# Attention weights the values of two key tiles in a row

## The diff under test

The weighting of key tiles is no longer done at the head of every step, one tile each, but at the head of every odd step, two tiles in a row. The tiles weighted at the odd step n are n - 3 and n - 2. The copy of the finished output of a pair moves, on ScalarE, from ahead of the second exponential of step 1 to ahead of the fourth.

```diff
-                        if kt == LAG - 1 and b == 1 and s:
+                        if kt == LAG - 1 and b == QB - 1 and s:
                             take_out(s - 1)
...
             for s in range(PAIRS):
                 for step in range(TPB):
                     of, at = searched(s, step)
-                    if s or step >= LAG:
-                        before = TPB * s + step - LAG
-                        weigh_values(before // TPB, before % TPB)
+
+                    if step % 2 and (s or step > LAG):
+                        for before in (TPB * s + step - LAG - 1, TPB * s + step - LAG):
+                            weigh_values(before // TPB, before % TPB)
                     if step == OUT_STEP and s:
                         turn_out(s - 1)
                     key_scores(s, step, 0)
```

## The computation

```python
Q, K, V = (proj(Wq, bq), proj(Wk, bk), proj(Wv, bv))
logits = jnp.einsum('bhqd,bhkd->bhqk', Q, K) / scale
logits = logits * scale_matrix
attn = jax.nn.softmax(logits, axis=-1)
out = jnp.einsum('bhqk,bhkd->bhqd', attn, V) * (1.0 + yellow * eps_adaptive)
```

## Where the time went without the edit

| | |
|---|---|
| time, median of 3 | 3633.74 us (3630.57 to 3641.79) |
| the profiled execution | 3638.36 us, span 3636.6 us |
| PE busy | 3363.2 us (92%) |
| PEld (weight loads) busy | 2174.6 us (60%) |
| DVE busy | 2246.4 us (62%) |
| ACT busy | 1740.8 us (48%) |
| DVE reductions L511, 1024 of them | 1207.8 us busy, 161.3 us idle before them |
| ACT exponentials L497, 2048 of them | 1064.7 us busy, 353.8 us idle before them |

### One profiled run, no edit

The page is one execution under the profiler, slowest core; times in us unless marked ns, Lnnn a source line. Parts: engine busy times, 40 slices in busy tenths (PEclk is TensorE's granted clock), DMA queues, the critical chain, the costliest instruction groups (busy, mean ns, idle before and its releaser), DMA issues. The chain is left out here.

```text
span 3636.6 us, 53672 instructions
## 1 busy us (share of the span) xinstructions
PE 3363.2 (92%) x20436; PEld 2174.6 (60%) x20437; DVE 2246.4 (62%) x2705; ACT 1740.8 (48%) x3232; POOL 406.5 (11%) x474
## 2 busy tenths in 40 slices
PE   6699999999999999988994999999999998699996
PEld 3333333333333333325663899999999998466665
DVE  4588888888888888803996443344433442544445
ACT  3267777777777777743441222222222231222224
POOL 1000000000000000002320111111111110143331
PEclk9789999999999999958997999999999997699998
DMA  4601111122111111002000000000000003311114
GB/s 144 154 14 27 27 27 27 31 32 32 27 27 27 27 27 27 1 9 78 1 0 24 1 0 0 0 0 0 0 0 0 0 0 132 134 46 45 45 46 147
DMA packets 68491, 126.33 MB, mean 35 GB/s; under 512 B 12544, under 2 KB 43392, under 8 KB 64896
## 3 DMA queue, kind: packets, MB, share of 16 engines
q1 hardware_dynamic: 61440, 105.58, 12.4%
q0 software_dynamic: 6912, 18.88, 1.7%
HBM read 89.56 MB, written 34.60 MB: 34 GB/s over the span
## 5 line engine op out<-in xcount | busy, mean ns | idle before, releaser
L511 DVE TENSOR_REDUCE top<-search 128x2 f32<-128x1024 f32 x1024 | 1207.8, 1222 | 161.3 <-PE search L550 157.0
L497 ACT ACTIVATE probs<-scoresT 128x512 f32<-128x512 f32 x2048 | 1064.7, 603 | 353.8 <-PE scoresT L561 351.8
L561 PE MATMUL scoresT<-qst,kst 49*128 49x512 f32 x2048 | 760.1, 456 | 28.6 <-ACT probs L497 8.9
L561 PEld LDWEIGHTS scoresT<-qst,kst 49*128 49x128 f32 x2048 | 345.4, 189 | 680.9 <-ACT probs L497 598.8
L550 PE MATMUL search<-kst,qst 48*128 48x512 f32 x2048 | 630.3, 449 | 40.5 <-DMA kst<-k_parts 20.1
L575 PE MATMUL outT<-probs,vstage 128*32 128x512 f32 x4096 | 562.6, 622 | 1.2
L550 PEld LDWEIGHTS search<-kst,qst 48*128 48x128 f32 x2048 | 283.1, 190 | 79.3 <-DVE top L511 36.3
L458 POOL COPY vstage<-values 128x272 f32<-128x272 f32 x32 | 13.5, 425 | 1416.9 <-PE outT L575 1319.4
L1140 DVE COPY attn<-B 128x1024 f32<-128x1024 f32 x32 | 39.2, 1225 | 208.8 <-PE B L1265 208.8
L575 PEld LDWEIGHTS outT<-probs,vstage 128*32 128x32 f32 x4096 | 82.5, 109 | 138.9 <-issue 72.9
L1667 ACT ACTIVATE m_h<-m_h 128x512 f32<-128x512 f32 x72 | 45.3, 630 | 196.1 <-DVE m_h L1697 196.1
(11 more groups left out here) (283 smaller groups left out, 5262.4 us busy)
## 6 DMA issues: line engine op xcount, KB each, us to landing
kst<-k_parts SPq DMA_DIRECT2D x192, 128.0 KB, 5.0
qst<-q_parts SPq DMA_DIRECT2D x192, 64.0 KB, 4.2
e_w<-in_L_ffn_W SPq DMA_DIRECT2D x3, 4096.0 KB, 29.6
q_parts<-parts SPq DMA_DIRECT2D x16, 512.0 KB, 3.2
k_parts<-parts SPq DMA_DIRECT2D x16, 512.0 KB, 4.8
back<-y_rows SPq DMA_DIRECT2D x16, 512.0 KB, 8.9
xs<-in_L_attn_x SPq DMA_DIRECT2D x2, 2048.0 KB, 13.4
x_rows<-xs SPq DMA_DIRECT2D x1, 4096.0 KB, 14.5
```

Of the source, the lines that this page charges most:

```text
L497: nc.scalar.activation(probs[:, kt % RING, b], bank_of(("keys", s, QB * kt + b))[:], ACT.Exp).then_inc(p_ready, 1)
L511: v.reduce_max(both, bank_of(("search", s, i))[:], AX.X).then_inc(two_used, 1)
L561: nc.tensor.matmul(bank_of(what)[:], kst[HALF * g:HALF * g + STACK + 1, s % RING, P * kt:P * kt + P], qst[HALF * g:HALF * g + STACK + 1, s ...
```

## Measured

The kernel now needs 9.0% more time.

The changed kernel takes 3963.77 us (median of 4, 3961.72 to 3967.89) against 3635.66 us for the kernel before on the same chip: the ratio is 1.0897, with a 95% interval of 1.0879 to 1.0915. It is 328 us slower, where 101 us were forecast.

What follows compares the result with a forecast made beforehand. No engine was taken as saturated; a 2.67 us loop through three engines (weighing, first scores, exponential, fourth scores) set the step. Joining weighings added 0.40 us to each of about 253 cycles, +101 us: 3736 us, between 3692 and 3776.

Steps and rivals of the forecast that it cites:

- 101 us: Attention stage: a two-step cycle of 5.73 us instead of 5.33, +0.40 us about 253 times; slower given 0.91.
- the clock is 1.00, so it has nothing to give: Attention stage: TensorE's granted clock is already 1.00, so no gain from it; no time was set for it.
- the bridge of banks: Joined weighing: two search and three score banks cannot keep DVE and ACT fed; DVE lacks scores about 1 us each cycle.
- the later copy changes next to nothing: ScalarE's output copy, once in sixteen steps: moving it later was claimed to change next to nothing.
- The other side: Joined weighing: filled banks carry DVE and ACT across, saving 0.14 us of start-up a cycle, 3598 us; faster given 0.06.

## Looking back

### Why the prediction was wrong

**The main cause.** Weighing two key tiles in a row makes TensorE's clock fall. The changed kernel takes 328 us more. With eight of its score matmuls given twice in each cycle (two steps, with one joined weighing), which changes nothing but how full the stretch between two joined weighings is, it takes 3723.38 us instead of 3963.77 us, and the clock between 300 and 1500 us is 1.00 instead of 0.84. So 3963.77 - 3723.38 = about 240 us of the loss is the clock, more if the doubled matmuls cost time of their own. The other 89 us (3723.38 - 3634.23) are what is left at full clock: VectorE (DVE) and ScalarE (ACT) stand idle behind each joined weighing.

**What failed: "the clock is 1.00, so it has nothing to give".** The prediction read the granted clock of 1.00 in a stretch of the kernel before as "no gain to be had", and carried it over to a kernel whose activity comes in other portions: its sum has no term for the clock, where the runs show about 240 us. The changed kernel alternates between a dense weighing of 1.86 us and 3.85 us of scores that are let through as banks come free. The clock falls from 2.4 to 1.2 GHz late in such a thin stretch or just behind it (0.50 from about 1023 us on in one cycle of the changed kernel, where the weighing starts at 1023.00). So it is above all the weighing, the heaviest piece, that runs at half the rate: 3.50 us instead of 1.86 us. DVE and ACT wait through it, and the cycle is 7.35 us instead of 5.70 us. Not every cycle is hit: between 300 and 1500 us, 109 of 175 joined weighings are, and 32% of the time is spent at the low clock. The Trainium skill, "TensorE: Matmul & The Clock Gate", section "A second HAM failure mode: psum-queue depth-cycling", describes a bf16 kernel whose short idle times between groups of matmuls, caused by cycling through PSUM banks, make the clock swing between the two levels. The trace agrees: stretches of 0.50 and 1.00 in turn, with the banks' releases as the waits in the thin part.

The trace of the kernel before had a warning, outside the stretch that the prediction read. Its last pair has no searches left; TensorE has one weighing and four key scores in each step, spread as in all the others. The granted clock there is 0.53 (columns: length, busy time and count of PE, PEld, DVE, ACT and POOL, granted clock, DMA share, GB/s):

```profile
1565.00:1630.00 65.00, 57.95 (x193) 15.69 (x193) 1.83 (x6) 31.81 (x62) 0.00 (x0) 0.53 0.00 1
```

There the clock fell with less work between the weighings and without any joined weighing.

**What was ruled out.** The dense weighing is not what is held back: the joined weighing ran in 1.85 us at a clock of 1.00 once the stretch between two of them was filled. The lower mean activity of a cycle of 5.7 us is not it: the kernel before, slowed to the same 5.7 us for two steps by a small copy on ScalarE, kept the clock at 1.00 between 300 and 1500 us and took 3733.76 us. The moved copy of the output is not it: put back to its old place in the changed kernel, it left 3964.42 us.

**What was right: the bridge of banks.** The prediction said that two search banks and three score banks cannot carry DVE and ACT across a joined weighing, and put the cycle at 5.73 us instead of 5.33 us. The cycle at full clock measures 5.70 us. Of its parts, the joined weighing was estimated at 1.85 us and takes 1.86; the fourth search was put near 3.2 us behind the first scores and starts at 3.18; DVE was to run dry for about 1 us and does for 1.07. The forecast of +101 us is near what the change costs without the clock: the two kernels that keep it (changed, with score matmuls given twice) measured +89 us with eight doubled in each cycle and +98 us with four. The total of +89 us is no exact test of the sum. With eight doubled, a pair of eight cycles takes 47.0 us instead of 43.8, 0.4 us in each cycle as forecast, but the last pair runs at a higher clock than in the kernel before (0.84 instead of 0.53) and gives some of it back. With the two weighings of the changed kernel set apart, the second one behind two key score matmuls and a search of the same step, the cycle is 5.36 us and the kernel took 3642.95 us in its one run: what costs is that nothing for DVE and ACT comes in between, not that two weighings share a step.

**Half right: "the later copy changes next to nothing".** The change also moves ScalarE's copy of a finished output two exponentials later. The forecast holds in the changed kernel, 3964.42 us with the copy back in its old place against 3963.77 us. It does not hold by itself: in the kernel before, the later copy alone cost 51 us (3689.55 against 3638.1 us), since the first weighing of a pair then waited 1.02 us for it, and behind 10 of 30 such gaps the clock sat at 0.50 for some 6.5 us as well.

**The other side.** The prediction's way to a faster kernel, 3598 us with the filled banks carrying both engines across the joined weighing, never came near: at full clock ACT stood idle for 1.67 us behind it and DVE for 1.07 us.

What stays open: why some cycles keep the clock and others with the same waits lose it. The cycle that began at 1013.45 us kept it, the next one did not. No run here changed only where in time a thin stretch falls.

### What to carry to other kernels

A granted clock of 1.00 is a property of the present order of the work, not a constant to cost a change with: before matmuls are bunched, look for the stretch that is left with too little, and price it at the lower clock as well. Put the heavy block of TensorE between pieces that feed the other engines, a few matmuls apart (here that brought the cycle from 5.70 to 5.36 us), and move no copy to where the next block has to wait for it. When a clock is low, a cheap test is to give some matmuls of the thin stretch twice: if the kernel gets faster with more work, the clock was the cause.

### What the runs showed that I had not expected

More work made the changed kernel faster: 1024 key score matmuls more, 232 us less. And a slower ScalarE in the kernel before did no harm to the clock where a bunching that had the same cycle at full clock did: 3733.76 us against 3963.77 us, with 5.72 us and 5.70 us for two steps. In the kernel before with the later copy alone, one idle gap of 1.02 us in a steady loop, whose step takes 2.67 us at full clock, was followed by 6.5 us at 1.2 GHz at some ends of pairs and by no fall at others. With a fall a pair took 47.2 us instead of 44.7.
